# Two graph layers with layer norms on one core: the transposing transfers of x1 move to the load queue, two groups of neighbour sums move ahead, layer 1 is split

### Which function is being tuned?

```python
# x: 4096 x 256 float32; adj: 4096 x 4096 int32 of 0 and 1 (about one in a thousand is 1)
def layer0(x, adj, w_self, w_neigh):
    s = adj @ x[:, 0]
    s = where(adj.sum(1) > 0, s, 0)
    return relu(x @ w_self.T + s[:, None] * w_neigh.sum(1)[None, :])

def layer1(x, adj, W_self, b_self, W_nb, b_nb, W_comb, b_comb):
    mask = (adj > 0)
    agg = mask @ x / maximum(mask.sum(1), 1)
    return relu(concat([x @ W_self + b_self, agg @ W_nb + b_nb]) @ W_comb + b_comb)

x = layernorm(x + layer0(x, adj, ...))
x = layernorm(x + layer1(x, adj, ...))
```

### What does the change do?

SP issues the transposing transfers of x1 for groups 4 to 6 in front of chunks 93, 109 and 125, and for group 7 behind the last chunk. For groups 4 and 5 the neighbour sums stand in front of the preceding group's diagonal and their columns in its middle; VectorE closes the preceding row behind `residual` of the new group. From group 4 on the first two layer-1 products stand in front of the last two columns of `row_until`.

```diff
+TURN_AT = {93: 4, 109: 5, 125: 6}
+SUMS_FIRST = (4, 5)
-SPLIT_BEHIND = {0: (8, 11, 8, 13), 1: (5, 8, 9, 12), 2: (6, 9, 10, 13), 3: (11, 14, 11, 15), 4: (10, 15, 10, 15),
-                5: (10, 15, 10, 15), 6: (12, 15, 12, 15)}
+SPLIT_BEHIND = {0: (8, 11, 8, 13), 1: (5, 8, 9, 12), 2: (6, 9, 10, 13), 3: (11, 14, 11, 15), 4: (15, 15, 15, 15),
+                5: (15, 15, 15, 15), 6: (15, 15, 15, 15)}
@@ sync
+            def turn_x1(g):
+                sp.wait_ge(S["l1_ready"], g * TPG)
+                for p in range(2):
+                    sp.wait_ge(S["x1r_ready"], 2 * (g - BY_DMA) + p + 1)
+                    sp.dma_start_transpose(x1T[p][:, :].rearrange("p (c i) -> p c i", i=P), x1r[p]
+                                           ).then_inc(x1T_in[p], 16)
             for n in range(1, GROUPS * CHUNKS):
+                if n in TURN_AT:
+                    turn_x1(TURN_AT[n])
                 if len(uses(n)) > 1:
                     sp.wait_ge(S["mask_ready"], uses(n)[-2] + 1)
                 load(n, slot_of(n))
+            turn_x1(GROUPS - 1)
@@ scalar
-            def x1_over(g, p):
-                if g < BY_DMA:
-                    x1_high(g, p)
-                    return
-                act.wait_ge(S["x1r_ready"], 2 * (g - BY_DMA) + p + 1)
-                act.dma_start_transpose(x1T[p][:, :].rearrange("p (c i) -> p c i", i=P), x1r[p]
-                                        ).then_inc(x1T_in[p], 16)
-                        if c == pair0:
-                            x1_over(g - 1, 0)
-                        if c == pair1 and g - 1 not in PAIRED:
-                            x1_over(g - 1, 1)
+                        if c == pair0 and g - 1 < BY_DMA:
+                            x1_high(g - 1, 0)
+                        if c == pair1 and g - 1 < BY_DMA and g - 1 not in PAIRED:
+                            x1_high(g - 1, 1)
-            x1_over(GROUPS - 1, 0)
-            x1_over(GROUPS - 1, 1)
@@ vector
                     residual(g, ALL)
+                    if g in SUMS_FIRST:
+                        close_row(g - 1, ALL)
                     normed(g, ALL)
-                if 2 <= g < GROUPS - 1:
+                if 2 <= g < GROUPS - 1 and g + 1 not in SUMS_FIRST:
                     close_row(g, ALL)
@@ tensor
             def diagonal(g):
+                if g + 1 in SUMS_FIRST:
+                    neighbour_sums(g + 1, 0, JT)
                 for k in range(TPG):
+                    if k == 2 and g + 1 in SUMS_FIRST:
+                        columns(g + 1)
                     y_of(g * TPG + k)
             for g in range(3, GROUPS):
                 lower = TPG * g
-                neighbour_sums(g, 7 * CT if g == 3 else 0, JT)
-                row_0(g - 1, (0,))
-                columns(g)
-                row_0(g - 1, (1, 2, 3))
+                if g in SUMS_FIRST:
+                    row_0(g - 1, range(TPG))
+                else:
+                    neighbour_sums(g, 7 * CT if g == 3 else 0, JT)
+                    row_0(g - 1, (0,))
+                    columns(g)
+                    row_0(g - 1, (1, 2, 3))
                 if g < BY_DMA:
                     turn_x1(g, 0)
                     turn_x1(g, 1)
+                else:
+                    layer1_products(g, 0)
+                    layer1_products(g, 1)
                 row_until(g, lower - 2, lower)
-                for k in range(TPG):
+                for k in range(0 if g < BY_DMA else 2, TPG):
                     layer1_products(g, k)
                 diagonal(g)
```

### What did one profiled run look like?

How to read it: one execution, slowest core, us unless ns; L and a number is a source line. 1 busy time by engine, 2 the same in 40 slices (tenths; PEclk the granted TensorE clock), 3 DMA queues, 4 the chain that set the end, 5 groups by cost and what they waited for, 6 DMA issues and landing times.

```text
span 357.8 us, 6835 instructions
## 1 busy us (share of the span) xinstructions
PE 336.7 (94%) x2743; PEld 264.6 (74%) x2743; DVE 207.3 (58%) x783; ACT 161.0 (45%) x197; POOL 13.8 (4%) x26
## 2 busy tenths in 40 slices
PE   7887999899999999979998999999999999999993
PEld 4665676647667967836884788678877888888882
DVE  3435597975967548506912690268006999461965
ACT  1435879798788776465643654200001224220200
POOL 8000000000000000000000120000000000000000
PEclk9999899999999999999999999999999999999998
DMA  7999999999999969997999798000200112200110
GB/s 283 410 376 409 410 407 409 410 406 409 406 407 384 403 230 313 330 305 274 367 194 321 257 366 241 0 2 14 48 2 1 60 60 89 90 30 31 40 50 32
DMA packets 32304, 82.99 MB, mean 232 GB/s; under 512 B 11168, under 2 KB 11824, under 8 KB 32272
## 3 DMA queue, kind: packets, MB, share of 16 engines
q1 hardware_dynamic: 21456, 72.16, 53.6%
q0 software_dynamic: 2368, 8.28, 6.1%
q10 hardware_dynamic: 8448, 2.10, 4.8%
HBM read 76.24 MB, written 4.19 MB: 225 GB/s over the span
## 4 chain that ended last, share of the span: by engine, by line
PE 64%; DMA 14%; DVE 14%; ACT 4%; ACTq 2%; issue 2%; SPq 0%; DVEq 0%
PE work L759 28%; DMA arena<-adjT_dram 14%; PE acc L759 8%; PE L L814 7%; PE L L759 6%; ACT mask L239 3%; PE S L743 3%; PE T L759 2%; PE S L759 2%; ACTq L252 2%; PE T L814 2%; DVE mask L411 2%; PE L L697 1%; DVE yhl L406 1%; DVE stats L424 1%
## 5 line engine op out<-in xcount | busy, mean ns | idle before, releaser
L759 PE MATMUL work<-yhl,mask 128*128 128x256 f16 x1312 | 146.5, 273 | 0.1
L759 PEld LDWEIGHTS work<-yhl,mask 128*128 128x128 fp8e4 x1312 | 128.3, 98 | 16.9 <-DVE mask L476 0.4
L239 ACT ACTIVATE mask<-arena 128x1024 fp8e4<-128x1024 int32 x95 | 97.9, 1053 | 60.6 <-DMA arena<-adjT_dram 48.3
L462 DVE SCALAR_TENSOR_TENSOR yhl<-L,yhl 128x256 f16<-128x256 f32 x24 | 10.1, 423 | 72.6 <-ACT yhl L259 72.6
L759 PE MATMUL acc<-yhl,mask 128*128 128x256 f16 x384 | 44.6, 273 | 0.0
L759 PEld LDWEIGHTS acc<-yhl,mask 128*128 128x128 fp8e4 x384 | 37.1, 98 | 6.9 <-issue 2.5
L239 ACT ACTIVATE mask<-mask 128x1024 fp8e4<-128x1024 int32 x33 | 34.3, 1053 | 10.3 <-DMA mask<-adjT_dram 10.3
L814 PE MATMUL L<-w_hi,x1T 128*128 128x512 f16 x96 | 31.5, 380 | 5.9 <-DMA x1T<-w 2.9
L259 ACT ACTIVATE yhl<-L 128x256 f16<-128x256 f32 x24 | 9.1, 379 | 48.1 <-PE L L814 48.0
L298 ACT ACTIVATE mask<-mask,shift,rstd 128x256 f32<-128x256 f32 x20 | 10.4, 589 | 32.6 <-DVE shift L643 32.6
L814 PEld LDWEIGHTS L<-w_hi,x1T 128*128 128x128 f16 x96 | 9.4, 98 | 18.9 <-DMA x1T<-w 3.5
(11 more groups left out here) (146 smaller groups left out, 326.4 us busy)
## 6 DMA issues: line engine op xcount, KB each, us to landing
arena<-adjT_dram SPq DMA_DIRECT2D x95, 512.0 KB, 7.3
mask<-adjT_dram SPq DMA_DIRECT2D x33, 512.0 KB, 8.4
mask<-xtile_dram POOLq DMA_DIRECT2D x7, 512.0 KB, 7.6
mask<-xT_dram POOLq DMA_DIRECT2D x6, 512.0 KB, 19.3
out_dram<-mask SPq DMA_DIRECT2D x10, 256.0 KB, 2.0
mask<-xtile_dram SPq DMA_DIRECT2D x1, 512.0 KB, 3.5
mask<-wc_dram POOLq DMA_DIRECT2D x1, 512.0 KB, 14.5
out_dram<-spare SPq DMA_DIRECT2D x2, 256.0 KB, 2.0
```

The source lines that it names most:

```text
L239: nc.scalar.activation(mask8[:, o:o + CT * IW], stage[slot_of(n)], ACT.Sign, saturate=False).then_inc(S["mask_ready"], 1)
L462: nc.vector.scalar_tensor_tensor(out=yhl[:, (2 * t + 1) * D:(2 * t + 2) * D], in0=L1_BANK[k][:, D:2 * D], scalar=Y_DOWN, in1=yhl[:, 2 * t ...
L759: last = mm(dst, mask8[:, o:o + P], yhl[:, (2 * j + part) * D:(2 * j + part + 1) * D], start=(clear and part == 0), stop=(stop and part == ...
```

### How fast was the old version?

| | before |
|---|---|
| median of 3 runs | 360.64 us (359.0 to 363.81) |
| the profiled execution's own time | 359.66 us |
| its span | 357.8 us |
| TensorE matmuls busy | 336.7 us, 94% |
| VectorE busy | 207.3 us, 58% |
| ScalarE busy | 161.0 us, 45% |
| chunk loads and other transfers of SP's queue | 72.16 MB, 53.6% of the DMA engines' time |
| transposing transfers | 2.10 MB, 4.8% |

### What was predicted before the run?

The prediction took TensorE as the bound (336.7 us of a 357.8 us span). Of 4.6 us of waits about 2.5 us come back: 360.6 - 2.5 = 358.1 us, 8 times in 10 between 355.3 and 361.8.

### Faster or slower?

Change in run time: -0.75%.

| | before | after |
|---|---|---|
| median | 361.44 us (358.27 to 365.09, 20 runs) | 358.10 us (356.73 to 361.33, 20 runs) |
| ratio to before | | 0.9925, 95% interval 0.9897 to 0.9954 |
| profiled execution, own time | 359.66 us | 359.34 us |
| its span | 357.8 us | 357.5 us |
| TensorE matmuls busy | 336.7 us | 337.1 us |

The ratio leaves out disturbed runs, so it is not quite the quotient of the medians. It says 0.75%, or 2.7 us of 361.4 us. The two profiled executions differ by 0.3 us only: that of before was a short one of its kernel, that of after a longer one than its median. They are read here for waits, not for their ends.

A forecast was written before the change was run, and what follows sets the result against it.

The forecast's parts named there:

- ScalarE goes on converting: Chunk stream: with SP issuing the transposes, ScalarE is no longer held until 184.23 us by two issues (1.25 and 3.64 us).
- x1 earlier by 3 us: Groups 4 and 5: earlier sums bring columns some 5 us sooner; closing the row between costs four operations of 0.48 us.
- 4.61 us of waits at most, about half of it comes back: TensorE, layer 1 of groups 4 and 5: four waits cap the gain unless the ends shorten; about 2.5 us return.
- The gain depends on the chunk stream: Fourth layer-1 product: its bank is freed after ScalarE's copy of y, behind the next group's last mask conversion.
- transposes and chunks would hinder each other in one queue: SP's queue: transposes queue behind and before chunks, making last conversions of groups 5 and 6 some 3 us later each.
- That should cover the waits for x1: Layer 1, groups 4 and 5: earlier x1 covers its waits although products are asked for 1.7 us earlier.
- Closing the row may hold TensorE for a few tenths twice: VectorE's close of the preceding row, now between sums and columns: may hold TensorE a few tenths of a us, twice.
- The way to the slow side: SP waits for x1 inside the chunk stream, earlier sums wait for masks: about 366 us; slower by over 2% given 0.04.

### Why was the prediction right?

The prediction was 358.1 us, by 2.5 us of 4.6 us of waits coming back. Measured were a median of 358.10 us and a ratio of 0.9925, that is 2.7 us. The main cause of the gain is that SP and no longer ScalarE issues the transposing transfers of x1. Issued by SP, in the queue of the chunk loads, group 5's landed 3.8 us after their issue; issued by ScalarE, in a queue of its own beside the loads, after 11.8 us. With everything else of the change kept and only the issuing put back to ScalarE, the kernel took 364.79 us, ratio 1.0103 (1.0025 to 1.0181), against 0.9925 with SP: 1.8% between the two issuers in this order of work. Two things change with the issuer and were not separated: the queue, and that SP sends no chunk while it waits for x1 and issues.

That 358.1 us was met to the tenth is in part luck. The half of the waits was a guess and not a sum, and of the two reasons given for it, one (ScalarE goes on converting) brought nothing that could be measured, and the other (x1 earlier by 3 us) was more than twice too large.

- **"4.61 us of waits at most, about half of it comes back": right.** The four waits are TensorE's in layer 1 of groups 4 and 5: for x1 (1.57 and 1.36 us), and for the bank of the fourth product (1.42 and 0.26 us). The profile after has 2.84 us of them left. The saving of 1.77 us there is below the 2.7 us by the ratio, and in that execution a lower clock took nearly all of it back: from 160 to 165 us TensorE was granted 0.68, where before it had 1.00. The six matmuls of group 4's fourth product took 2.19 us instead of 1.46, and the 32 of the neighbour sums behind it 2.73 us instead of 1.84: 1.6 us. In profiles without this drop the waits of 2.40 and 2.42 us went with spans of 355.6 and 355.3 us (without the earlier sums, and without the split). Over all executions the clock moved the other way: the median of the clock granted over the whole span was 0.994 after (20 executions) and 0.989 before (29). Where it was 0.994 or more, the median time was 357.83 us after (13 executions) and 359.06 us before (5), 1.2 us apart. So part of the 2.7 us goes with a higher clock; whether the shorter waits bring that is not tested.
- **"The gain depends on the chunk stream": right.** The fourth product waits for a bank that is free only after ScalarE's last conversion of the next group's chunks. For group 5 this conversion ended at 194.18 us before and 190.32 us after, and the wait in front of the product went. Group 4's did not move: its last conversion ended at 160.22 and 160.02 us. There SP waited 1.7 us for x1 and needed 1.34 and 4.17 us to issue the two transposes, sending no chunk meanwhile, as foreseen.
- **"With SP issuing them, ScalarE goes on converting": true, but of no measured value.** With SP issuing and ScalarE held for 3.9 us at the same two places, the kernel took 359.10 us, ratio 0.9938 (0.9892 to 0.9984). The chunks land during the hold and are converted back to back behind it.
- **The queue was seen the wrong way round.** The prediction only feared that transposes and chunks would hinder each other in one queue. The 2112 packets of group 5's transposes took 37.2% of the 16 engines' time over 20 us in a queue beside the loads and 15.8% (group 7's) with no loads: there, being beside was the expensive place. It is not always so: group 4's took 18.6% over 20 us beside the loads in the same profile and landed after 6.4 us. The Trainium skill, "DMA: Bandwidth & Descriptors", section "Queues, rings and completion order", says that each DMA engine takes turns between the queues that have work, a packet at a time. The landing of 11.8 against 3.8 us would agree with this, that of 6.4 us beside the loads and 6.7 us in their queue (group 4) does not show it, and no trace here shows the turns themselves. The same page, section "Issuing engines are not separate DMA queues", says that issuing from several engines only saves the time of issuing; here group 5's landing was 8 us shorter with SP as the issuer, which that sentence doesn't lead one to expect.
- **"x1 earlier by roughly 3 us": mis-sized.** The prediction took the columns (the neighbour sums turned, from which VectorE computes x1) 5 us sooner. In the kernel before, group 5's began 6.31 us behind the start of group 4's diagonal (162.94 to 169.25 us: diagonal 3.49, sums 1.84, one tile of row 0 0.98). In the new order sums and half a diagonal, 1.84 + 1.75 = 3.59 us by the same durations, still stand in front: 2.7 us sooner, of which closing the row in between takes 1.9. That leaves an estimate of 0.8 us. For group 4 the first half of x1 was written at 146.10 us instead of 147.42: 1.3 us sooner. For group 5 it was written at 179.63 us instead of 179.27, with the 1.6 us of the clock drop in front of it. Without the earlier sums the kernel took 358.16 us, ratio 0.9953 (0.9915 to 0.9991), so they are not shown to matter.
- **"That should cover the waits for x1": right, mostly for other reasons.** Group 4's wait for x1 fell from 1.57 to 0.31 us and group 5's from 1.36 us to none; with SP's issuing alone, without earlier sums or split, both were gone, too. For group 5 the shorter landing covered the wait. For group 4 the landing was as long as before (6.7 against 6.4 us), but the issue came 3.4 us sooner (146.20 against 149.59 us): 1.3 us of this is the earlier x1, and 2.1 us that SP issued as soon as x1 was there, where ScalarE had stood behind a conversion that waited for its chunk.
- **"Closing the row may hold TensorE for a few tenths twice": did not happen.** Between 130 and 245 us TensorE has no wait but the two of group 4.
- **The way to the slow side (SP waits for x1 in the chunk stream, about 366 us) did not come.** SP waited for x1 for 7.0 us in three places, and the chunks still came in time for group 5. But 364.79 us did come with the transposes left on ScalarE: in the longest of its executions the wait in front of group 4's first product was 7.34 us, mainly because the transpose landed 11.5 us after its issue, and by 1.5 us because the split asks for x1 sooner.

Open: what the sums and the split add to SP's issuing. SP's issuing alone gave 359.14 us, ratio 0.9971 (0.9931 to 1.0011), and the whole change 0.9925 (0.9897 to 0.9954); the intervals overlap. Open too: whether the short landing comes from the common queue or from the pause of the loads. Transposes issued by ScalarE with SP held back meanwhile would tell.

### What carries over to other kernels?

When a small, urgent transfer runs beside a deep stream of loads, look at how long it takes to land, not only at who issues it: issued by the engine that issues the loads, between two of them, it may land sooner than from a queue of its own. Look also at what its issuer waits for first: here ScalarE issued 2.2 us after the data was there. An engine that is held while its inputs pile up in free slots catches up; the hold costs only what the slots can't absorb. Before an operation is moved ahead to make a result earlier, add up what still stands in front of it and what is put behind it: here an expected lead of 5 us for the columns became 1.3 us for x1 where it could be read.

### What did the runs show of the hardware that was not expected?

- The same transposing transfer landed after 3.1 to 3.4 us with no chunk load under way, after 3.1 to 6.9 us in the queue of the chunk loads, and after 4.9 to 12.1 us in another queue beside them.
- In the queue of the loads, the landing went with how long SP had sent no chunk before the first transpose of a group. After a pause of 2.0 us or more it was 3.3 to 4.9 us (nine cases in the five profiles with SP issuing), after a shorter one 4.3 to 6.9 us (six cases).
- The issue itself is not of constant length: SP's second transpose of group 4 took 4.17 us to issue, that of group 5 1.63 us. On ScalarE it took 3.48 and 3.64 us, and 1.33 us for group 7, when no chunk was under way.
- TensorE's clock fell to its lower level behind these waits in some executions and not in others. Behind a wait of 2.39 us (SP's issuing alone) the window from 160 to 165 us was granted 0.66, behind one of 2.42 us (no split) 1.00. Behind the wait of 7.34 us the five microseconds from 160 us on had 0.57. Such a drop cost 1.6 us where it was reckoned above, nearly as much as the 1.77 us that the change saved in waits.
